# Adjacency aggregation with residual and layer norm on 8 cores: one early input block moves from SyncE's DMA queue to ScalarE's

## The chip, the cores and the metric

The kernel runs on the 8 cores of one Trainium2 chip. Every core runs the same program on its own 512 rows of the output and reads its own copy of the operands from memory; the cores don't talk to each other. The metric is the device time in microseconds of the slowest core, as a median of runs. PE stands for TensorE's matmuls, PEld for its weight loads, DVE for VectorE, ACT for ScalarE, POOL for GpSimd, SP for SyncE; SPq is SyncE issuing a DMA.

## What is computed

All in fp32, with x (4096 x 512), adj (4096 x 4096), a weight (512 x 512) and a bias (512):

```python
def reference(x, adj, weight, bias):
    output = jnp.matmul(adj, jnp.matmul(x, weight)) + bias
    return layernorm(x + output, axis=-1, eps=1e-05)   # no scale, no shift
```

## The kernel before

Each core first sums agg = x^T adj^T for its 512 rows over all 4096 nodes, and then multiplies agg by the weight. A block is 128 nodes: 128 partitions of 512 columns of x beside 512 columns of the core's transposed adjacency, 256 KB each. For accuracy each operand is split into a high part (rounded to fp32r) and a low part (operand less high part), and every product is three matmuls: high by high, high by low, low by high.

The 32 blocks come as 20 pieces. Blocks 0 to 3 are the opening: x and adjacency are transferred separately, and ScalarE rounds x (L308) while VectorE rounds the adjacency (L421) and makes both low parts (L397). TensorE takes an opening block in three groups of four matmuls: high by high (L566) once both high parts are there, then low x (L569), then low adjacency (L572). Blocks 4 to 7 are single pieces of 512 KB, and the rest are 12 doubles of 1 MB; ScalarE makes their high parts (L325, L323), VectorE their low parts (L397), TensorE the matmuls (L535 to L537). Seven of the doubles use a product scheme with seven instead of eight products, for which VectorE also makes sums (L406 to L415) whose parts are split too (L317, L397).

All input transfers are issued by SyncE in piece order into its one queue: x of block 0 (L260), adjacency of block 0 (L261), x of block 1 (L260), and so on up to the adjacency of block 3, then the singles (L263) and doubles (L265). Later doubles wait until an older piece's low parts are made, because the raw buffer holds 10 blocks; blocks 0 to 9 go without a wait. Each x of the opening has a semaphore of its own (`opening_x_landed`), and its adjacency has `landed`. TensorE bridges the time until block 0 with 20 matmuls on a constant (L559). ScalarE starts with a small activation that makes the one table load happen (L303), then waits for x of block 0 (L307).

Of the kernel before, what the change touches and what calls it, by code (L numbers as in the profile page):

```python
# [34 lines left out]
DMA = 16  # L35


OPENING = 2 * KB
SINGLES = 4 * KB
SEVEN = "SWSSWWSWWWWS"  # L40
KINDS = "O" * OPENING + "s" * (SINGLES - OPENING) + SEVEN
PIECES = [(b, b + 1) for b in range(SINGLES)] + [(b, b + KB) for b in range(SINGLES, BLOCKS, KB)]
COLUMNS = {"O": 4, "s": 4, "S": 8, "W": 14}
X, ADJ = 0, 1
# [13 lines left out]
assert len(KINDS) == len(PIECES) and FBLOCKS == TILES == 2 * KB and FEATURES == ROWS  # L58
assert KINDS[SINGLES] == KINDS[LAST_PIECE] == "S"

# [25 lines left out]
def piece_of(block):  # L86

    return next(i for i, (first, behind) in enumerate(PIECES) if first <= block < behind)


def build_program():
# [8 lines left out]

    opening_blocks = operands[0:OPENING * P].rearrange("p (s j) -> (p s) j", s=2).rearrange(
        "(k s p) (h c) -> p k s h c", s=2, p=P, c=HALF)
    single_blocks = operands[OPENING * P:SINGLES * P].rearrange("(k p) (q c) -> p k q c", p=P, c=HALF)
    double_blocks = operands[SINGLES * P:].rearrange("(n p b) j -> n p (b j)", p=P, b=KB).rearrange(
        "n p (q c) -> p n q c", c=HALF)
# [4 lines left out]
    with ExitStack() as ctx:  # L110
# [3 lines left out]
        def sem(name):  # L114
            return ctx.enter_context(nc.semaphore(name))
# [35 lines left out]

        opening_x_landed = [sem(f"opening_x_landed{i}") for i in range(OPENING)]
        landed = [sem(f"landed{i}") for i in range(len(PIECES))]
# [66 lines left out]
        def raw_quarters(i, first, behind, step=1):  # L220

            return raw[:, raw_first(i) + first:raw_first(i) + behind:step]

        def raw_piece(i):

            return raw_quarters(i, 0, COLUMNS["s" if i < SINGLES else "S"])

        def raw_x(i):

            return raw_quarters(i, 0, 2)  # L230

        def raw_adj(i):

            return raw_quarters(i, 2, 4)
# [12 lines left out]
        @block.sync  # L247
        def _(sp):
            for i, (first, behind) in enumerate(PIECES):
                if behind > RAW_BLOCKS:  # L250

                    before = piece_of(behind - 1 - RAW_BLOCKS)
                    if before < OPENING:
                        sp.wait_ge(adj_lo_ready, before + 1)
                    else:
                        sp.wait_ge(lo_ready, before - OPENING + 1)
                    if KINDS[before] == "W":
                        sp.wait_ge(crossed_ready, SEVENTHS.index(before) + 1)
                if i < OPENING:
                    sp.dma_start(raw_x(i), opening_blocks[:, i, X]).then_inc(opening_x_landed[i], DMA)  # L260
                    sp.dma_start(raw_adj(i), opening_blocks[:, i, ADJ]).then_inc(landed[i], DMA)  # L261
                elif i < SINGLES:
                    sp.dma_start(raw_piece(i), single_blocks[:, i - OPENING]).then_inc(landed[i], DMA)  # L263
                else:
                    sp.dma_start(raw_piece(i), double_blocks[:, i - SINGLES]).then_inc(landed[i], DMA)  # L265
                if i == WEIGHT_LOADED:
                    sp.dma_start(w_raw[:], weight_blocks).then_inc(weight_landed, DMA)
            sp.dma_start(bias_all[:], bias.unsqueeze(0).to_broadcast([P, FEATURES])).then_inc(bias_landed, DMA)
            sp.dma_start(residual[:], x_tiles).then_inc(rows_landed, DMA)
            sp.dma_start(eye_raw[:], identity).then_inc(eye_landed, DMA)  # L270

            for t in range(TILES):

                if t < 2:
                    sp.wait_ge(normalized, t + 1)
                elif t == 2:
                    sp.wait_ge(third_normalized, 1)
                else:
                    sp.wait_ge(left_normalized, 1)
                    sp.wait_ge(right_normalized, 1)  # L280
                sp.dma_start(out_tiles[:, t], normal[:, t]).then_inc(stored, DMA)
            sp.wait_ge(stored, TILES * DMA)
# [17 lines left out]
        def _(act):  # L300

            act.wait_ge(exponent_ready, 1)
            nc.scalar.activation(table_warm[:], exponent[:], ACT.Square).then_inc(table_loaded, 1)  # L303

            for i, kind in enumerate(KINDS):
                if kind == "O":
# [376 lines left out]
```

## Time and profile before

| | us |
|---|---|
| median of 3 runs (lowest to highest) | 109.01 (108.86 to 109.73) |
| the profiled execution | 109.06 |
| its span on the slowest core, core 0 | 107.4 |
| spans of the other cores | 106.2 to 107.1 |
| outside that span (109.06 - 107.4) | 1.66 |
| TensorE busy on core 0 | 100.5 (94%) |
| VectorE busy on core 0 | 83.5 (78%) |
| ScalarE busy on core 0 | 57.4 (53%) |

Times in the rows are microseconds from the start of a core's span. A busy TensorE isn't TensorE at its peak, since its matmuls are pipelined and their ends are modelled. The idle time in brackets behind a row is that of its engine just before the row, with what ended it.

### The profile page before, as it was taken

To read this page: it belongs to the slowest core of one execution; us is meant where nothing else is said; L and a number is where in the kernel's file an instruction comes from. 1 tells how busy PE (TensorE), PEld (TensorE's weight loads), DVE (VectorE), ACT (ScalarE), POOL (GpSimd) and SP (SyncE) were. 2 spreads that over 40 slices of the span, in tenths; PEclk is the share of its full clock that TensorE was granted. 3 is DMA by queue.
4 is the path that set the end of the run, shared out by engine and by line. 5 is a ranking of instruction groups with operands and counts; after the bars stand their busy time and mean duration, and the time that the engine had idled before them with its cause. 6 is when DMAs were issued, how large, how long until landed. Compare 5 with 4: busy or idle time off the path is not lost.

```text
span 107.4 us, 1721 instructions; the slowest of 8 cores (106.2 to 107.4 us)
## 1 busy us (share of the span) xinstructions
PE 100.5 (94%) x592; PEld 88.1 (82%) x592; DVE 83.5 (78%) x103; ACT 57.4 (53%) x72; POOL 7.4 (7%) x12
## 2 busy tenths in 40 slices
PE   5997997999999999999999999999999999999930
PEld 4666885888888998888999889999999988688920
DVE  0328908907989999999999999999999989853430
ACT  5222138455189606696209690897999404635531
POOL 0000000000000000000000000000000296002130
PEclk9999999999999999999999999999999999999999
DMA  2979889999999999999979980000000000000252
GB/s 44 200 259 333 284 291 372 311 348 345 329 323 348 329 308 311 313 357 333 308 259 342 251 271 2 0 0 0 6 0 0 0 0 0 0 3 0 104 193 100
DMA packets 5384, 20.36 MB, mean 189 GB/s; under 512 B 512, under 2 KB 640, under 8 KB 3840
## 3 DMA queue, kind: packets, MB, share of 16 engines
q1 hardware_dynamic: 5376, 20.25, 58.3%
q8 instruction: 5, 0.08, 0.3%
q14 instruction: 3, 0.02, 0.1%
HBM read 19.20 MB, written 1.05 MB: 188 GB/s over the span
## 4 chain that ended last, share of the span: by engine, by line
PE 79%; DMA 10%; SPq 3%; ACT 2%; DVE 1%; issue 1%; POOLq 1%; ACTq 0%; DVEq 0%
PE agg L535 17%; PE agg L537 17%; PE agg L536 17%; DMA raw<-operands 10%; PE acc L537 6%; PE acc L536 6%; PE acc L535 6%; PE acc L618 3%; PE acc L612 3%; PE acc L613 3%; SPq L261 2%; SPq L260 2%; DVE lo L397 1%; ACT hi L325 1%; POOLq L110 1%
## 5 line engine op out<-in xcount | busy, mean ns | idle before, releaser
L397 DVE TENSOR_TENSOR lo<-raw,hi 128x512 fp32r<-128x512 f32 (+3 forms) x24 | 33.6, 1420 | 6.6 <-ACT hi L325 6.4
L535 PE MATMUL agg<-hi 128*128 128x512 f32 (+1 forms) x98 | 33.8, 345 | 0.6 <-DVE lo L397 0.6
L536 PE MATMUL agg<-lo,hi 128*128 128x512 f32 (+1 forms) x98 | 33.7, 344 | 0.0
L537 PE MATMUL agg<-hi,lo 128*128 128x512 f32 (+1 forms) x98 | 33.7, 344 | 0.0
L317 ACT ACTIVATE hi<-sums 128x2048 fp32r<-128x2048 f32 x7 | 13.4, 1920 | 18.1 <-DVE sums L415 18.1
L535 PEld LDWEIGHTS agg<-hi 128*128 128x128 f32 x98 | 18.6, 190 | 3.0 <-issue 1.0
L537 PEld LDWEIGHTS agg<-hi,lo 128*128 128x128 f32 x98 | 18.6, 190 | 2.2
L536 PEld LDWEIGHTS agg<-lo,hi 128*128 128x128 f32 x98 | 18.6, 190 | 2.1
L325 ACT ACTIVATE hi<-raw 128x2048 fp32r<-128x2048 f32 (+1 forms) x9 | 13.7, 1528 | 7.3 <-DMA raw<-operands 7.2
L397 DVE TENSOR_TENSOR lo<-sums,hi 128x2048 fp32r<-128x2048 f32 x7 | 16.0, 2286 | 0.4 <-ACT hi L317 0.4
L537 PE MATMUL acc<-hi,lo 128*128 128x256 f32 x56 | 15.8, 283 | 0.0
L536 PE MATMUL acc<-lo,hi 128*128 128x256 f32 x56 | 15.8, 283 | 0.0
L535 PE MATMUL acc<-hi 128*128 128x256 f32 x56 | 15.8, 283 | 0.0
L323 ACT ACTIVATE hi<-raw 128x1536 fp32r<-128x1536 f32 x7 | 10.3, 1476 | 2.0 <-DMA raw<-operands 1.1
L292 POOL TENSOR_TENSOR residual<-residual,bias_all 128x512 f32<-128x512 f32 x4 | 5.0, 1290 | 84.6 <-DVE w_lo L446 84.6
L536 PEld LDWEIGHTS acc<-lo,hi 128*128 128x128 f32 x56 | 10.7, 192 | 0.1
L535 PEld LDWEIGHTS acc<-hi 128*128 128x128 f32 x56 | 10.7, 192 | 0.1
L537 PEld LDWEIGHTS acc<-hi,lo 128*128 128x128 f32 x56 | 10.7, 192 | 0.0
L353 ACT ACTIVATE hi<-w_raw 128x512 fp32r<-128x512 f32 (+1 forms) x5 | 2.7, 547 | 6.6 <-DVE w_raw L481 6.6
L421 DVE CAST hi<-raw 128x512 fp32r<-128x512 f32 x4 | 1.7, 427 | 5.6 <-DMA raw<-operands 5.5
L612 PE MATMUL acc<-w_hi,hi 128*128 128x512 f32 (+1 forms) x16 | 5.8, 363 | 0.0
L613 PE MATMUL acc<-w_lo,hi 128*128 128x512 f32 (+1 forms) x16 | 5.8, 363 | 0.0
(68 smaller groups left out, 110.4 us busy)
## 6 DMA issues: line engine op xcount, KB each, us to landing
raw<-operands SPq DMA_DIRECT2D x12, 1024.0 KB, 10.8
raw<-operands SPq DMA_DIRECT2D x8, 256.0 KB, 5.8
raw<-operands SPq DMA_DIRECT2D x4, 512.0 KB, 11.1
w_raw<-weight SPq DMA_DIRECT2D x1, 1024.0 KB, 11.6
residual<-x_rows SPq DMA_DIRECT2D x1, 1024.0 KB, 10.1
out<-sums SPq DMA_DIRECT2D x4, 256.0 KB, 2.1
bias_all<-bias SPq DMA_DIRECT2D x1, 256.0 KB, 7.3
eye_raw<-identity SPq DMA_DIRECT2D x1, 64.0 KB, 10.3
```

The costliest lines, as they stand in the source:

```text
L292: nc.gpsimd.tensor_tensor(residual[:, t], residual[:, t], bias_all[:], ALU.add).then_inc(residual_ready, 1)
L317: nc.scalar.activation(quarters(hi, i - 1, 6, 14), sums[:, w % 2], ACT.Copy).then_inc(sums_hi_ready, 1)
L323: nc.scalar.activation(quarters(hi, i, 0, 6), raw_quarters(i, 1, 7), ACT.Copy).then_inc(hi_ready, 1)
L325: nc.scalar.activation(quarters(hi, i, 0, COLUMNS[kind]), raw_piece(i), ACT.Copy).then_inc(hi_ready, 1)
L353: nc.scalar.activation(agg_hi[:, f, rows], joined[:, f, rows], ACT.Copy).then_inc(agg_hi_ready, 1)
L397: return nc.vector.tensor_tensor(destination, source, high.bitcast(FP32), ALU.subtract)
L535: nc.tensor.matmul(target, left_hi, right_hi, start=start, stop=False)
L536: nc.tensor.matmul(target, left_hi, right_lo, start=False, stop=False)
L537: return nc.tensor.matmul(target, left_lo, right_hi, start=False, stop=stop)
L612: nc.tensor.matmul(target, agg_hi[:, f, cuts[t]], w_hi[:, f, columns], start=f == 0 and j != right, stop=False)
L613: nc.tensor.matmul(target, agg_hi[:, f, cuts[t]], w_lo[:, f, columns], start=False, stop=False)
L618: return nc.tensor.matmul(target, agg_lo[:, f, cuts[t]], w_hi[:, f, columns], start=False, stop=f == FBLOCKS - 1)
```

## The change

SyncE's loop over the pieces leaves out block 1. Before it issues block 2 it waits until x of block 0 has landed. ScalarE issues the two transfers of block 1, x and adjacency, right behind the activation that loads its table; their semaphores, sources and destinations are the same, and ScalarE's own wait for x of block 0 comes after them. Nothing else is changed.

```diff
 OPENING = 2 * KB
+OTHER_QUEUE = 1
 SINGLES = 4 * KB
...
                 if i < OPENING:
+                    if i == OTHER_QUEUE:
+                        continue
+                    if i == OTHER_QUEUE + 1:
+                        sp.wait_ge(opening_x_landed[0], DMA)
                     sp.dma_start(raw_x(i), opening_blocks[:, i, X]).then_inc(opening_x_landed[i], DMA)
                     sp.dma_start(raw_adj(i), opening_blocks[:, i, ADJ]).then_inc(landed[i], DMA)
...
             act.wait_ge(exponent_ready, 1)
             nc.scalar.activation(table_warm[:], exponent[:], ACT.Square).then_inc(table_loaded, 1)
+            act.dma_start(raw_x(OTHER_QUEUE), opening_blocks[:, OTHER_QUEUE, X]).then_inc(opening_x_landed[OTHER_QUEUE], DMA)
+            act.dma_start(raw_adj(OTHER_QUEUE), opening_blocks[:, OTHER_QUEUE, ADJ]).then_inc(landed[OTHER_QUEUE], DMA)
```

## Rows read from the trace of the kernel before

**Rows 1.** Spans and mean granted TensorE clock of three of the cores.

```profile
core 0: 107.4 us, clock 0.998
core 1: 106.2 us, clock 0.995
core 2: 107.1 us, clock 0.995
```

**Rows 2.** Grouped lines, core 0: busy us, mean ns, idle before and releaser.

```profile
L535 PE MATMUL agg<-hi 128*128 128x512 f32 (+1 forms) x98 | 33.8, 345 | 0.6 <-DVE lo L397 0.6
```

**Rows 3.** Chain of waits, core 0: start us, length us, what.

```profile
4.82 10.24 DMA raw<-operands
...
17.68 0.47 PE agg L535
```

**Rows 4.** Timeline of core 0's first 9 us: start, length, instruction, idle before.

```profile
1.07 0.38 SPq L260 DMA_DIRECT2D raw<-operands  x1
...
1.28 1.28 ACT L303 ACT_TABLE_LOAD   x1 [1.28 <-DVE exponent L393]
1.51 0.42 SPq L261 DMA_DIRECT2D raw<-operands  x1
...
2.58 0.20 ACT L303 ACTIVATE table_warm<-exponent 128x1 f32<-128x1 f32 x1
...
4.07 0.63 ACT L308 ACTIVATE hi<-raw 128x512 fp32r<-128x512 f32 x1 [1.29 <-DMA raw<-operands]
...
4.46 0.43 DVE L421 CAST hi<-raw 128x512 fp32r<-128x512 f32 x1 [3.26 <-DMA raw<-operands]
4.80 1.29 DVE L397 TENSOR_TENSOR lo<-raw,hi 128x512 fp32r<-128x512 f32 x2
4.82 2.71 SPq L263 DMA_DIRECT2D raw<-operands  x4
...
5.03 1.16 PE L566 MATMUL agg<-hi 128*128 128x512 f32 x4
...
7.13 0.63 ACT L308 ACTIVATE hi<-raw 128x512 fp32r<-128x512 f32 x1 [2.44 <-DMA raw<-operands]
...
8.65 0.71 PE L566 MATMUL agg<-hi 128*128 128x512 f32 x2 [0.64 <-DVE hi L421]
```

**Rows 5.** Windows of half a microsecond, core 0; last columns PEclk, DMA share, GB/s.

```profile
2.00:2.50 0.50, 0.50 (x4) 0.36 (x3) 0.00 (x0) 0.50 (x1) 0.00 (x0) 1.00 0.90 188
2.50:3.00 0.50, 0.50 (x5) 0.31 (x3) 0.00 (x0) 0.27 (x2) 0.00 (x0) 1.00 0.79 254
3.00:3.50 0.50, 0.50 (x4) 0.37 (x3) 0.00 (x0) 0.00 (x0) 0.00 (x0) 1.00 0.81 291
3.50:4.00 0.50, 0.50 (x4) 0.35 (x3) 0.00 (x0) 0.00 (x0) 0.00 (x0) 1.00 0.92 328
...
5.00:5.50 0.50, 0.50 (x4) 0.46 (x3) 0.50 (x2) 0.00 (x0) 0.00 (x0) 1.00 0.00 0
```

**Rows 6.** Timeline of core 2, TensorE, from block 0 to block 4.

```profile
5.60 1.80 PE L566 MATMUL agg<-hi 128*128 128x512 f32 x4
...
8.16 1.08 PE L572 MATMUL agg<-lo,hi 128*128 128x512 f32 x4
9.35 1.17 PE L566 MATMUL agg<-hi 128*128 128x512 f32 x4
...
17.63 0.39 PE L535 MATMUL agg<-hi 128*128 128x512 f32 x1
```

**Rows 7.** Timeline of core 1, TensorE, block 0's and block 4's first matmuls.

```profile
5.44 1.48 PE L566 MATMUL agg<-hi 128*128 128x512 f32 x4
...
16.84 0.39 PE L535 MATMUL agg<-hi 128*128 128x512 f32 x1
```

**Rows 8.** Timelines of core 0, VectorE and TensorE, late in the run.

```profile
73.89 2.29 DVE L397 TENSOR_TENSOR lo<-sums,hi 128x2048 fp32r<-128x2048 f32 x1
...
77.11 0.28 PE L535 MATMUL acc<-hi 128*128 128x256 f32 x1
```

## Prediction

> **What bounds the kernel now.** I read the spans of the cores first: the slowest, core 0, takes 107.4 us, core 1 106.2, core 2 107.1 [rows 1]. The profiled execution took 109.06 us, 1.66 more than that span; the runs' median is 109.01, so a sum against 109.06 can be read as one against the median.
>
> Next, which waits hold TensorE up. In the grouped lines its first kind of matmul of the main loop (L535) has 0.6 us of idle time over all 98 of its instructions, put down to the subtraction that makes a low part (L397) [rows 2]. The chain of waits says where: block 4's transfer, issued at 4.82, ends 10.24 later at 15.06, is split, and TensorE takes it up at 17.68 [rows 3]. From there on TensorE waits for nothing, so a core's end is the start of its first L535 plus a tail: 107.4 - 17.68 = 89.72 on core 0, 106.2 - 16.84 = 89.36 on core 1, 107.1 - 17.63 = 89.47 on core 2 [rows 1, 4, 6, 7]. The question is only when the first L535 starts on the worst core.
>
> That start is the later of two things. One is the moment when block 4 is ready. The other is the start of block 0's matmuls (L566) plus four blocks without a gap: 16.84 - 5.44 = 11.40 us on core 1, which had no wait in between [rows 7]. On core 2 it is 17.63 - 5.60 = 12.03, and of that a gap ahead of block 1: its three groups follow at 0.92, so after 8.16 block 1 could have begun at 9.08 and began at 9.35, 0.27 late. So core 2 needs 11.76 without a gap; its first four matmuls took 1.80 against 1.16 on core 0 [rows 4, 6].
>
> Block 0 starts 0.57 after its adjacency has landed: VectorE rounds it at 4.46, TensorE starts at 5.03 [rows 4]. Its x, landed by 4.07, isn't the last to come. After 4.46 nothing lands until x of block 1 at 7.13, and in the middle of that the DMA engines move 0 GB/s for the half microsecond from 5.0 [rows 4, 5]. A piece of 256 KB (0.262 MB) takes 0.9 us at 291 GB/s, so of the 2.67 us between the two landings some 1.8 are this pause. It costs core 0 its wait of 0.64 ahead of block 1 [rows 4].
>
> A second chain runs close behind: VectorE ends one low part of the late seven-product pieces at 73.89 + 2.29 = 76.18, and TensorE uses it at 77.11 [rows 8]. So on core 0 later landings cost nothing up to 0.93 us, and an earlier start of TensorE alone is worth at most 0.93.
>
> **The change, part by part.** *SyncE's two issues go away and it waits for block 0's x.* Queued behind this wait are the loads of blocks 2 and 3, all later ones, weight, bias, rows and identity. Its issues follow at (4.82 - 1.51)/7 = 0.47 us. Released at 4.07 it issues four pieces and reaches block 4 at 4.07 + 1.9 = 5.95 instead of 4.82, 1.1 us later. I cost that at nothing: block 4 took 10.24 us from issue to landing [rows 3], while the first transfer's bytes came within 0.9 to 1.4 us of its issue at 1.07 [rows 4, 5], so some 9 of the 10 us are queueing. The cover is gone where the queues run dry: block 2's bytes come 1.0 us after 4.07, and until then block 1's 0.52 MB (1.6 us at 328 GB/s) must still be moving. If they are not, the gap lands on block 4 and, past 0.93 us, on the second chain.
>
> *ScalarE issues two transfers.* Each takes 0.38 to 0.43 us on SyncE [rows 4], 0.86 together. ScalarE is idle from 2.78 to its first split at 4.07 [rows 4], so this is hidden with 0.43 to spare; with no cover it would be late by at most 0.86, and block 0 waits for its adjacency 0.39 longer than for its x anyway.
>
> *When does x of block 1 leave?* In the old program it is SyncE's third issue, at about 1.95. Now it stands behind the table load in ScalarE's program, which can mean two things. If ScalarE first finishes, it leaves at 2.58 + 0.20 = 2.78; if the instruction stream is read on while the engine works, at about 1.3, when the table load starts [rows 4]. No row shows a transfer issued by ScalarE. The nearest row is VectorE's: the subtraction at 4.80 starts before the rounding ends (4.46 + 0.43 = 4.89) although a semaphore wait (L422) stands between them [rows 4], so that wait was taken while the engine still worked. I take 1.3 as likelier; 2.78 stays as a rival. The Trainium skill's Perfetto Trace Analysis, section Sequencer Loop, says that a sequencer pushes an engine instruction into a queue, where it waits, and carries out control instructions itself. By that rule the table load holds no transfer back, and the change's "behind" is one of program text only; the row on VectorE agrees, and no run here shows it for a table load.
>
> *What two queues do to block 0's adjacency.* Alone in SyncE's queue, x and adjacency of block 0 are moved by 4.0: the half-microseconds from 2.0 carry 188, 254, 291 and 328 GB/s, 0.53 MB [rows 5]. With ScalarE's queue fed from 1.3, its bytes start at about 2.35 and, shared evenly, SyncE's 0.07 MB moved until then leave 0.46 MB, during which 0.91 MB must move in all: 0.98 MB, of which 0.53 by 4.0 and 0.45 at 328 GB/s, so 5.4, 1.4 us later. If ScalarE's first issue has to wait out SyncE's first (0.4 us), sharing starts at 2.75 with 0.16 MB done, 0.89 MB in all, 5.1: 1.1 us later. If the queues don't share, 0. I take 1.2 us, near the sharing end, since nothing in the program ranks the queues. The Trainium skill's DMA: Bandwidth & Descriptors, section Queues, rings and completion order, has each DMA engine take turns between the queues that have work, packet by packet. By it the delay is the full 1.1 to 1.4; the trace before has one data queue and can't show it.
>
> *The sum.* On core 2, block 0 starts at 5.60 + 1.2 = 6.80. By then block 1 is there (its share of the 0.98 MB), so four blocks follow without a gap: 6.80 + 11.40 = 18.20, or 18.56 with core 2's own 11.76. Plus 89.47 that is 107.67 to 108.03, and with 1.66 outside the span 109.3 to 109.7. I take 109.5, +0.4 us. Most of the 1.2 us vanishes because TensorE would have waited later anyway: core 0, 5.03 + 1.2 + 11.4 = 17.63, is not late at all. The bounds: no sharing, 109.1; 1.4 us, 7.0 + 11.76 + 89.47 + 1.66 = 109.9.
>
> **The rivals.** *It does as it says: ScalarE issues at 2.78.* Bytes of block 1 come from 3.8, as block 0's end at 4.0: block 0 is untouched, nothing runs dry, and block 2, coming from 5.1, takes some turns from block 1's adjacency, half of the 0.5 us until 5.6. Time 109.0 (108.7 to 109.6). For it: ScalarE's 1.28 us of table load is a long step; against it, the row on VectorE.
>
> *The pause falls on block 0's adjacency: slower.* The pause comes today with the third piece, after 0.53 MB, when block 0 is through. If ScalarE's queue takes turns from about 2.35, only half of those bytes are block 0's and the adjacency stands in the pause. Then block 0 starts 0.5 us (the empty window) to 1.8 us (the landing gap) later still: core 2 at 7.3 to 8.6, and with 11.76, 89.47 and 1.66 that is 110.2 to 111.5; I take 110.8. It decides from the point where the adjacency's last bytes come after the pause's start. For it: by my own sum they end at 5.1 to 5.4. Against it: if the pause belongs to SyncE's long queue or to block 1's data, it need not stop block 0's.
>
> *The second queue fills the pause: faster.* If the pause is one queue's, block 1 moves through it and block 4 comes sooner. Block 0 isn't faster, so core 2 loses only its 0.27: 17.36 + 89.47 + 1.66 = 108.5. With an adjacency that lands at core 0's 4.46 (start at 5.03) it is 107.9. I take 108.4. Core 0, at most 0.93 better, ends below that. For it: the engines stand empty with three issues queued. Against it: it needs ScalarE's queue not to delay block 0.
>
> **How the numbers follow.** Chances: forecast 0.38, ScalarE late 0.27, pause on block 0 0.20, pause filled 0.15. About 1% (1.09 us: 107.97 to 110.15) is what a measurement here can tell from no change. Slower by more: the pause case, and a little of the forecast's upper tail, 0.23. Faster by more: the far end of the last case, 0.06. Within 1%: 0.71. The range from 108.2 to 110.9 leaves out about the lower half of the filled pause (0.07) and nearly the upper half of the pause case (0.09).
>
> **What would show it.** ScalarE's two issues stand in the timeline at about 1.3 and 1.75, overlapping its table load, or after 2.78. VectorE's first rounding (L421) on core 0 moves from 4.46 to about 5.7; the second, of block 1, follows closely, and L566's later waits are gone. The first L535 on the worst core is at about 18.2 to 18.6 and the tail keeps its 89.4 to 89.7. The forecast is wrong if the first L421 hasn't moved, if it comes after 6.5 (the pause on it), if the tail grows (VectorE's chain, fed later, took over), or if the half microsecond of 0 GB/s is gone.

## The result, and the profile after

The kernel became slower: a median of 112.38 us (111.53 to 113.06) against 108.97 (108.86 to 109.73) for the kernel before beside it, a ratio of 1.029 with a 95% interval of 1.026 to 1.033. This ratio and those below are of the executions in which no die of the chip was slowed. The profiled execution took 113.06 us, 1.66 more than its slowest core's span, as before. All lines behind the edit have moved by 5 to 7: L421 of before is L428, L566 is L573, L535 is L542.

The spans of the cores come first, three of them as in [rows 1]:

```profile
core 0: 109.6 us, clock 0.974
core 1: 111.4 us, clock 0.962
core 2: 106.8 us, clock 1.000
```

Core 1 has become the slowest, and core 2 is faster than it was (107.1). The mean granted clock has fallen on cores 0 and 1 and not on core 2. Both differences between the cores are the subject of what follows. (The mean doesn't tell everything: core 4 took 110.8 us at 0.992.)

The timeline of core 1 (start, length, instruction, idle time before it) answers to [rows 4, 7]:

```profile
1.06 0.38 SPq L265 DMA_DIRECT2D raw<-operands  x1
...
1.28 1.28 ACT L308 ACT_TABLE_LOAD   x1 [1.28 <-DVE exponent L400]
1.34 0.41 ACTq L309 DMA_DIRECT2D raw<-operands  x1
1.50 0.42 SPq L266 DMA_DIRECT2D raw<-operands  x1
1.78 0.45 ACTq L310 DMA_DIRECT2D raw<-operands  x1
...
3.81 0.33 SPq L265 DMA_DIRECT2D raw<-operands  x1
3.81 0.63 ACT L315 ACTIVATE hi<-raw 128x512 fp32r<-128x512 f32 x1 [1.04 <-DMA raw<-operands]
...
4.74 0.63 ACT L315 ACTIVATE hi<-raw 128x512 fp32r<-128x512 f32 x1 [0.29 <-DMA raw<-operands]
...
7.58 0.43 DVE L428 CAST hi<-raw 128x512 fp32r<-128x512 f32 x1 [6.38 <-DMA raw<-operands]
...
8.15 2.04 PE L573 MATMUL agg<-hi 128*128 128x512 f32 x4 [3.26 <-DVE hi L428]
...
9.99 1.91 PE L576 MATMUL agg<-hi,lo 128*128 128x512 f32 x4
...
14.76 1.07 PE L576 MATMUL agg<-hi,lo 128*128 128x512 f32 x4
...
22.01 0.39 PE L542 MATMUL agg<-hi 128*128 128x512 f32 x1
```

Three things are to be seen. ScalarE issues at 1.34 and 1.78, inside its table load of 1.28 to 2.56. X of block 0 is there at 3.81 and x of block 1 at 4.74, but the adjacency of block 0, issued second of all by SyncE, lands only at 7.58. And TensorE, idle for 3.26 us, then needs 2.04 us for four matmuls that take 1.16 at their best [rows 4], and 1.91 for the next four, while the same form takes 1.07 at 14.76.

The sum closes with the tail that the prediction used. The worst first L542 is 22.01, against 17.68 [rows 3], 4.33 later; the tail is 111.4 - 22.01 = 89.39 against 89.72, 0.33 shorter; 4.0 us, as between the two profiled executions (113.06 and 109.06). Core 1's own start moved by 22.01 - 16.84 = 5.17 us, in two parts: block 0 begins 8.15 - 5.44 = 2.71 later, and blocks 0 to 3 take 13.86 instead of 11.40, 2.46 more [rows 7].

Where the first part comes from is in the windows of core 1 (busy time of PE, PEld, DVE, ACT and POOL, then the granted clock, the DMA share and GB/s), as in [rows 5]:

```profile
4.00:4.50 0.50, 0.50 (x6) 0.42 (x4) 0.00 (x0) 0.44 (x1) 0.00 (x0) 1.00 1.28 373
4.50:5.00 0.50, 0.40 (x4) 0.10 (x1) 0.00 (x0) 0.26 (x1) 0.00 (x0) 1.00 1.99 209
5.00:5.50 0.50, 0.00 (x0) 0.00 (x0) 0.00 (x0) 0.37 (x1) 0.00 (x0) 1.00 0.52 66
5.50:6.00 0.50, 0.00 (x0) 0.00 (x0) 0.00 (x0) 0.00 (x0) 0.00 (x0) 1.00 1.10 131
6.00:6.50 0.50, 0.00 (x0) 0.00 (x0) 0.00 (x0) 0.00 (x0) 0.00 (x0) 1.00 0.21 82
...
8.00:9.00 1.00, 0.85 (x2) 0.78 (x3) 1.00 (x3) 0.45 (x1) 0.00 (x0) 0.50 1.07 389
...
13.00:14.00 1.00, 1.00 (x4) 0.81 (x3) 0.82 (x2) 0.66 (x1) 0.00 (x0) 0.50 1.28 246
...
15.00:16.00 1.00, 1.00 (x6) 0.84 (x5) 0.98 (x2) 0.65 (x1) 0.00 (x0) 1.00 0.85 246
```

The pause of [rows 5] is still there. On this core it is thin traffic rather than none: from 5.0 to 6.5 only (66 + 131 + 82) x 0.5 us = 0.14 MB move, which at 328 GB/s is 0.43 us of work in 1.5. So about 1.1 us is lost, and this time with the adjacency of block 0 unfinished. The second part is in the clock column: 0.50, which is 1.2 of 2.4 GHz, from the first matmul after the idle time until about 14 us.

The column can't be read without the durations beside it. The warm-up matmuls of core 1 and core 4 (ns: lowest, median, highest):

```profile
L566 PE MATMUL acc<-const-bfloat16-1.0 x20: 272/421/421, 1.1 to 4.6; 128*128 128x256 bf16 x20
...
L566 PE MATMUL acc<-const-bfloat16-1.0 x20: 372/421/421, 1.1 to 5.1; 128*128 128x256 bf16 x20
```

Core 1's warm-up starts at 421 ns a matmul and reaches 272, so the clock rose in it, and later fell. Core 4's never gets under 372: its clock had not risen yet, and the first four matmuls of block 0 take 2.04 us as well, until the rate doubles at about 13 us. The column reads 1.00 all that time, as it does over the 421 ns of core 1, so before the first rise it says nothing. On cores 0, 1, 3, 5 and 6 the clock fell (0.50 from between 7.5 and 8.8 to between 11.1 and 14.3); on cores 4 and 7 it rose late.

Who was served ahead of the adjacency is in the DMA view of core 1, first for 3 to 4 us (queue: packets, MB, share; q1 is SyncE's, q10 ScalarE's):

```profile
q10 hardware_dynamic: 137, 0.25, 69.0%
q1 hardware_dynamic: 59, 0.10, 27.3%
```

Before 3 us ScalarE's queue has moved 3 packets only. In the microsecond shown, in which the old program finished block 0, it moved two and a half times the bytes of SyncE's. From 4 to 5 us SyncE's leads:

```profile
q10 hardware_dynamic: 50, 0.10, 95.6%
q1 hardware_dynamic: 106, 0.19, 67.9%
```

So by 5.0 SyncE's queue has moved 0.21 + 0.10 + 0.19 = 0.50 MB (the last packets may be block 2's), block 0 is 0.52, and yet the adjacency lands only at 7.58. It lands with its last share. In the packet records a transfer of 256 KB is 128 packets of 2 KB and 16 of 4 bytes. I read the 16 as the ends of the shares of the 16 DMA engines, since on every core of both kernels VectorE's rounding follows the last of them by 0.40 to 0.78 us. On core 1 eleven of the adjacency's 16 come at 4.45 to 4.63, four at 5.39 to 5.47 and the last at 6.84; in the old program all 16 come at 4.03 to 4.32. So eleven shares came 0.3 to 0.4 us later, beside the bytes of block 1, and the rest of the delay is a wait for shares caught in the pause. In it single packets of 2 KB, which mostly take 0.08 us, last 0.6 to 1.8 us, in both queues. Cores 5 and 7 look alike (10 and 14 shares by 4.9, the last at 6.59 and 6.90); on cores 0, 3, 4 and 6 no share ends before 5.5, and the two causes can't be told apart so plainly.

Core 2 is the control within the same run. Its timeline:

```profile
5.78 0.43 DVE L428 CAST hi<-raw 128x512 fp32r<-128x512 f32 x1 [4.58 <-DMA raw<-operands]
...
6.35 1.16 PE L573 MATMUL agg<-hi 128*128 128x512 f32 x4 [1.27 <-DVE hi L428]
...
17.34 0.39 PE L542 MATMUL agg<-hi 128*128 128x512 f32 x1
```

Here the traffic was thin for a quarter of a microsecond at 4.50 (115 GB/s) and stopped only in the one at 6.25 (0 GB/s). The adjacency was through by then, and block 0 began only 0.75 us later than before [rows 6]. TensorE was idle for 1.27 us, the clock stayed at 1.00, and the blocks followed without a gap in 17.34 - 6.35 = 10.99 us. That core gained 0.3 us by the change. On the seven others block 0 began at 7.60 to 8.15 and four blocks took 12.57 to 13.86 us.

### The profile page after: what moved, and what is told of

It is laid out like the page before. It is cut to its first block, busy times and chain, and to the rows that moved or that the text cites. A ratio compares the mean times of both kernels' runs of the same rounds, so it can differ in the third digit from the quotient of the medians.

```text
span 111.4 us, 1722 instructions; the slowest of 8 cores (106.8 to 111.4 us)
## 1 busy us (share of the span) xinstructions
PE 102.5 (92%) x592; PEld 90.5 (81%) x592; DVE 83.1 (75%) x103; ACT 57.7 (52%) x72; POOL 7.4 (7%) x12
## 4 chain that ended last, share of the span: by engine, by line
PE 89%; DMA 5%; ACT 1%; DVE 1%; issue 1%; POOLq 1%; SPq 0%; DVEq 0%; ACTq 0%
PE agg L542 16%; PE agg L544 16%; PE agg L543 16%; PE acc L544 6%; PE acc L543 6%; PE acc L542 6%; DMA raw<-operands 5%; PE agg L573 5%; PE agg L579 4%; PE agg L576 4%; PE acc L625 3%; PE acc L619 3%; PE acc L620 3%; POOLq L111 1%; PE agg L625 0%
## 5 line engine op out<-in xcount | busy, mean ns | idle before, releaser
L542 PE MATMUL agg<-hi 128*128 128x512 f32 (+1 forms) x98 | 33.7, 344 | 0.0
L543 PE MATMUL agg<-lo,hi 128*128 128x512 f32 (+1 forms) x98 | 33.7, 344 | 0.0
L543 PEld LDWEIGHTS agg<-lo,hi 128*128 128x128 f32 x98 | 18.6, 190 | 2.1
L542 PEld LDWEIGHTS agg<-hi 128*128 128x128 f32 x98 | 18.6, 190 | 2.1
L543 PE MATMUL acc<-lo,hi 128*128 128x256 f32 x56 | 15.8, 283 | 0.0
L542 PE MATMUL acc<-hi 128*128 128x256 f32 x56 | 15.8, 283 | 0.0
L543 PEld LDWEIGHTS acc<-lo,hi 128*128 128x128 f32 x56 | 10.7, 192 | 0.1
L542 PEld LDWEIGHTS acc<-hi 128*128 128x128 f32 x56 | 10.7, 192 | 0.1
L573 PE MATMUL agg<-hi 128*128 128x512 f32 x16 | 5.7, 490 | 3.3 <-DVE hi L428 3.3
L573 PEld LDWEIGHTS agg<-hi 128*128 128x128 f32 x16 | 3.9, 249 | 4.4 <-issue 3.5
L428 DVE CAST hi<-raw 128x512 fp32r<-128x512 f32 x4 | 1.7, 421 | 6.4 <-DMA raw<-operands 6.4
```

The source lines that it names most:

```text
L542: nc.tensor.matmul(target, left_hi, right_hi, start=start, stop=False)
L543: nc.tensor.matmul(target, left_hi, right_lo, start=False, stop=False)
L573: nc.tensor.matmul(agg[:, f], cut(hi, i, 0, f), part(hi, i, 2, 4), start=i == 0, stop=False)
```

## The experiments

My theory after the traces: two separate losses, (a) the adjacency of block 0 shares the DMA engines with block 1 and so runs into the pause, and (b) the longer idle time that this gives TensorE costs clock. The rivals: SyncE's wait is to blame; the two issues cost ScalarE; the clock fell for a reason of its own; the pause belongs to block 1's data or to the queue. Line numbers differ by a few between the kernels. "After" stands for the changed kernel. Each ratio is against executions of the old program taken beside it, whose medians were 109.73 us for the first four experiments, 109.40 for the next four and 109.05 for the last two.

**Keep TensorE busy until the late adjacency comes.** After, with a longer warm-up:

```diff
-WARM_UP = 20
+WARM_UP = 36
```

> The changed kernel with 36 instead of 20 warm-up matmuls, so that TensorE stays busy until block 0's adjacency is there. Theory (two costs: block 0's adjacency lands 1.5 to 2.7 us later, and TensorE, idle for 2 to 3 us before it, then works for some 4 us at half the granted clock): the DMAs stay as they are, the granted clock is 1.00 from 8 us on, the first L542 on the worst core falls from 22.0 to about 19.1, time about 110 us. Rival (the late landing is the whole cost, the clock only accompanies it): no change, 112 us.

Measured: 110.35 us, 1.007 of the kernel before (1.005 to 1.009), so of the 2.9 points 2.2 are gone. Core 1's TensorE timeline:

```profile
8.21 1.16 PE L573 MATMUL agg<-hi 128*128 128x512 f32 x4 [1.12 <-DVE hi L428]
9.21 1.09 PE L576 MATMUL agg<-hi,lo 128*128 128x512 f32 x4
...
19.21 0.39 PE L542 MATMUL agg<-hi 128*128 128x512 f32 x1
```

Block 0 starts as late as in the changed kernel (8.21 against 8.15), yet four blocks take 19.21 - 8.21 = 11.00 us instead of 13.86; on all cores it is 10.98 to 11.02. The transfers are as late as before (adjacency at 6.35 to 7.64 over the cores). The warm-up now reaches 272 or 273 ns on every core, and the clock column stays at 1.00. So (b) is a loss of its own, 2.2 points, and (a) alone leaves 0.7.

**Make ScalarE's issues really wait for the table load.** After, with a wait ahead of them:

```diff
+            act.wait_ge(table_loaded, 1)
             act.dma_start(raw_x(OTHER_QUEUE), opening_blocks[:, OTHER_QUEUE, X]).then_inc(opening_x_landed[OTHER_QUEUE], DMA)
```

> The changed kernel, but ScalarE waits for its warming activation's own semaphore before it issues block 1, so that its issues really come after 2.78 us. Theory (ScalarE's early issue at 1.34 takes turns with block 0): block 0's adjacency lands at 4.4 to 5.2 again, the first L542 is at 16.8 to 17.7, time 108.5 to 109.5. Rival (a second queue or SyncE's wait costs by itself): 110 us or more.

Measured: 110.17 us, 1.005 (1.001 to 1.009). Core 1's timeline:

```profile
2.86 0.38 ACTq L310 DMA_DIRECT2D raw<-operands  x1
...
4.75 0.43 DVE L429 CAST hi<-raw 128x512 fp32r<-128x512 f32 x1 [3.55 <-DMA raw<-operands]
...
5.32 1.29 PE L574 MATMUL agg<-hi 128*128 128x512 f32 x4
...
9.45 0.93 PE L574 MATMUL agg<-hi 128*128 128x512 f32 x3 [1.02 <-DVE hi L429]
...
18.57 0.39 PE L543 MATMUL agg<-hi 128*128 128x512 f32 x1
```

With the same transfers in the same two queues, issued 1.5 us later, the adjacency lands at 4.57 to 5.70 over the cores, close to the 4.45 to 5.16 of before, and the clock loss is gone. Now block 1 waits, 0.27 to 1.53 us over the cores, which the expectation didn't have: its bytes start only at 4.07 to 4.33 and run into the pause. The first L543 is at 17.22 to 18.79 instead of the 16.8 to 17.7 expected, and the time is above the 108.5 to 109.5. This is what the change says it does, and it gains nothing.

**SyncE's wait alone**, in the old program:

```diff
                 if i < OPENING:
+                    if i == 2:
+                        sp.wait_ge(opening_x_landed[0], DMA)
                     sp.dma_start(raw_x(i), opening_blocks[:, i, X]).then_inc(opening_x_landed[i], DMA)
```

> The kernel before with SyncE's wait alone: SyncE issues blocks 0 and 1 and goes on to block 2 when block 0's x has landed; ScalarE issues nothing. Theory: the wait is hidden, 108.6 to 109.4. Rival (SyncE's late issues of blocks 2 to 9 cost): 110 us or more, with the gap in front of block 2 or 4.

Measured: 109.38 us, 0.999 (0.994 to 1.003). The adjacency lands at 4.63 to 5.40, and block 2's first issue is at 4.31 on core 7, the slowest. The wait costs nothing that these executions can tell.

**ScalarE's issues alone**, that is after without SyncE's wait:

```diff
-                    if i == OTHER_QUEUE + 1:
-                        sp.wait_ge(opening_x_landed[0], DMA)
```

> The changed kernel without SyncE's wait: ScalarE issues block 1 at 1.34, SyncE issues blocks 0, 2, 3 and on without stopping. Theory (the early second queue is the cost): 112 us as with both, within 1 us; block 0's adjacency still lands after 5.5. Rival (SyncE's wait is the cost): 109 us.

Measured: 112.88 us, 1.031 (1.026 to 1.036), the whole loss. Core 6's timeline:

```profile
1.34 0.41 ACTq L307 DMA_DIRECT2D raw<-operands  x1
...
7.95 0.43 DVE L426 CAST hi<-raw 128x512 fp32r<-128x512 f32 x1 [6.75 <-DMA raw<-operands]
...
8.52 2.05 PE L571 MATMUL agg<-hi 128*128 128x512 f32 x4 [2.99 <-DVE hi L426]
...
21.99 0.39 PE L540 MATMUL agg<-hi 128*128 128x512 f32 x1
```

The same picture as in the changed kernel: a late adjacency, then half rate (on this core, as on core 4 there, the warm-up hadn't raised the clock). SyncE's wait is out as a cause, together with the experiment before it. ScalarE isn't held up by its two issues either: in the changed kernel core 1 rounds x of block 0 at 3.81, when only the adjacency is missing.

**Is the pause tied to block 1's data?** The old program, with block 1 loaded from block 0's addresses:

```diff
+SOURCE = [0, 0, 2, 3]
...
-                    sp.dma_start(raw_x(i), opening_blocks[:, i, X]).then_inc(opening_x_landed[i], DMA)
-                    sp.dma_start(raw_adj(i), opening_blocks[:, i, ADJ]).then_inc(landed[i], DMA)
+                    sp.dma_start(raw_x(i), opening_blocks[:, SOURCE[i], X]).then_inc(opening_x_landed[i], DMA)
+                    sp.dma_start(raw_adj(i), opening_blocks[:, SOURCE[i], ADJ]).then_inc(landed[i], DMA)
```

> The kernel before with block 1's two transfers reading block 0's bytes again (block 1's part of the sum is replaced by block 0's); same queue, sizes and order. If the pause of the DMA engines at 4 to 6 us belongs to block 1's addresses, x of block 1 lands near 5.2 instead of 5.5 to 7.5 and no quarter microsecond is empty. If it belongs to the time or to the number of bytes moved, it stays: an empty stretch between 4.2 and 6 us on most cores, x of block 1 at 5.5 to 7.5.

Measured in one execution: 109.39 us. X of block 1 lands at 5.47 to 8.12 over the cores. The windows of core 3 have the pause where it was:

```profile
5.00:5.50 0.50, 0.12 (x2) 0.00 (x0) 0.25 (x1) 0.03 (x1) 0.00 (x0) 1.00 0.73 12
5.50:6.00 0.50, 0.18 (x1) 0.21 (x2) 0.50 (x2) 0.50 (x1) 0.00 (x0) 1.00 0.00 0
```

So block 1's addresses are not its cause.

**The price of the half rate without any late transfer.** The old program with a shorter warm-up:

```diff
-WARM_UP = 20
+WARM_UP = 8
```

> The kernel before with 8 instead of 20 warm-up matmuls, so that TensorE is idle for some 2 us before block 0, as in the changed kernel, while every transfer stays where it was. Theory (the idle stretch itself costs clock): block 0 starts at 5.0 to 5.7 as before, the granted clock shows 0.5 for some us after it, blocks 0 to 3 take 12.5 to 14 us instead of 11.4 to 12.6, time 110 to 111 us. Rival (no cost of its own): 109 us.

Measured: 110.47 us, 1.009 (1.005 to 1.012). Core 4's TensorE timeline:

```profile
1.10 1.87 PE L559 MATMUL acc<-const-bfloat16-1.0 128*128 128x256 bf16 x8 [1.10 <-PEq L92]
5.77 2.04 PE L566 MATMUL agg<-hi 128*128 128x512 f32 x4 [2.81 <-DVE hi L421]
7.62 1.91 PE L569 MATMUL agg<-hi,lo 128*128 128x512 f32 x4
...
19.64 0.39 PE L535 MATMUL agg<-hi 128*128 128x512 f32 x1
```

Block 0 comes about as in the old program (5.05 to 6.05 over the cores), TensorE is idle for 2.09 to 3.08 us ahead of it, and then runs at the same 2.04 and 1.91 us for four: 13.87 us for four blocks here, 12.31 to 13.88 over the cores. So the half rate needs no second queue. The clock column, however, reads 1.00 from 4 to 12 us on all eight cores, against the 0.50 expected, and the warm-up tells why:

```profile
L559 PE MATMUL acc<-const-bfloat16-1.0 x8: 372/418/418, 1.1 to 2.5; 128*128 128x256 bf16 x8
```

Eight matmuls never raised the clock on any core (lowest 370 to 373 ns). This run therefore prices a block 0 at the half rate; it is the case of cores 4 and 7 of the changed kernel, and doesn't show that idle time makes a risen clock fall. It costs less than in the changed kernel; part of the reason is that the old program's wait ahead of block 1 is gone here on every core.

**Does the old program itself lose clock?** The same with more warm-up:

```diff
-WARM_UP = 20
+WARM_UP = 24
```

> The kernel before with 24 instead of 20 warm-up matmuls, which reach to about 5.5 to 6.3. Theory: the four first matmuls of block 0, slower on five of the eight cores, run at full rate; the worst core is held by landings of blocks 1 to 4 and gains little: 108.6 to 109.2 us. Rival: the warm-up overshoots block 0 and delays it, 109.3 to 109.8.

Measured: 109.32 us, 1.000 (0.998 to 1.003). Block 0 starts at 5.81 to 6.04, held up by the longer warm-up, and block 1 still waits (0.89 us on core 7). That is the rival's delay, and its number by the median, and no loss by the ratio. The first four matmuls take 1.16 to 1.37 us, against up to 1.88 in the old program, so not quite the full rate on every core. More warm-up is worth something only where block 0 is late, and on its own gains nothing.

**Does the pause move with the stream?** The old program, with SyncE held until the table is loaded:

```diff
+            sp.wait_ge(table_loaded, 1)
             for i, (first, behind) in enumerate(PIECES):
```

> The kernel before with SyncE's first transfer held until ScalarE's warming activation is done, so that the whole stream of transfers starts 1.7 to 1.8 us later. If the pause goes with the bytes moved or the time since the first transfer, it moves too, to 6 to 7.5 us, behind 0.5 to 0.8 MB. If it stands at a time of the execution (4.2 to 5.8 us), it now comes behind less than 0.4 MB and holds block 0 itself; then block 0 starts after 8 us.

Measured in one execution: 112.25 us. The first issue is at 2.87, 1.8 us later than the old 1.07. Two windows of core 0:

```profile
5.00:5.50 0.50, 0.50 (x3) 0.05 (x1) 0.00 (x0) 0.00 (x0) 0.00 (x0) 1.00 1.05 356
...
7.00:7.50 0.50, 0.04 (x1) 0.07 (x1) 0.50 (x2) 0.00 (x0) 0.00 (x0) 1.00 0.00 0
```

At 5.0, where the old program stands empty, 356 GB/s move, and the empty window has gone to 7.0. Over all kernels and cores here, the first quarter of a microsecond under 100 GB/s starts 2.7 to 4.9 us behind the first issue, on most 3 to 4, and behind 0.4 to 1.1 MB, so neither a moment of the run nor one number of bytes fixes it. The loss of time is again a late block 0 (6.94 to 7.57) and, on the worst core, a slow one (13.79 us for four blocks).

**Half the dose: only x of block 1 by ScalarE.** In the old program:

```diff
+OTHER_QUEUE = 1
...
+                    if i == OTHER_QUEUE:
+                        sp.wait_ge(opening_x_landed[0], DMA)
+                    else:
+                        sp.dma_start(raw_x(i), opening_blocks[:, i, X]).then_inc(opening_x_landed[i], DMA)
...
+            act.dma_start(raw_x(OTHER_QUEUE), opening_blocks[:, OTHER_QUEUE, X]).then_inc(opening_x_landed[OTHER_QUEUE], DMA)
```

> The changed kernel with half the dose: ScalarE issues x of block 1 alone at 1.34; its adjacency goes back to SyncE, behind the wait for block 0's x. Theory (block 0's adjacency has to take turns with whatever the other queue holds, and is then caught by the pause): with 256 KB less beside it, the adjacency ends by about 4.8 and lands at 4.8 to 5.8 on most cores, ahead of the pause; block 0 at 5.4 to 6.4, time 109 to 110.3. Rival (any early transfer of ScalarE costs the same): 112 us.

Measured: 111.77 us, 1.024 (1.017 to 1.030), a miss. Half the foreign bytes were enough: on core 0 the adjacency lands at 7.11 and four blocks take 21.49 - 7.69 = 13.80. Core 1 escaped (landed at 5.63, block 0 at 6.20, 11.00 us, span 106.7), as core 2 did in the changed kernel. The other landings lie between, at 6.26 to 7.18, and each of these seven cores then took 12.57 to 13.80 us for four blocks.

**Block 0 itself over two queues.** The old program, with only the adjacency of block 0 issued by ScalarE:

```diff
-                    sp.dma_start(raw_adj(i), opening_blocks[:, i, ADJ]).then_inc(landed[i], DMA)
+                    if i != OTHER_QUEUE:
+                        sp.dma_start(raw_adj(i), opening_blocks[:, i, ADJ]).then_inc(landed[i], DMA)
...
+            act.dma_start(raw_adj(OTHER_QUEUE), opening_blocks[:, OTHER_QUEUE, ADJ]).then_inc(landed[OTHER_QUEUE], DMA)
```

Here OTHER_QUEUE is 0.

> The kernel before with only block 0's adjacency moved to ScalarE's queue, behind the table load in program order; SyncE doesn't wait. Theory (two queues take turns): x and adjacency of block 0 land together, both near 4.3 to 4.8, x later than before and the adjacency no earlier unless SyncE's x of block 1 takes turns with it too; block 0 at 5.0 to 5.8, time 108.8 to 109.8. Rival (a second queue adds throughput): the adjacency lands 0.3 us or more before 4.4, block 0 at 4.7, time 108.5.

Measured: 111.07 us, 1.019 (1.016 to 1.023), a miss as well. Core 6's timeline:

```profile
1.34 0.41 ACTq L306 DMA_DIRECT2D raw<-operands  x1
...
4.10 0.63 ACT L311 ACTIVATE hi<-raw 128x512 fp32r<-128x512 f32 x1 [1.32 <-DMA raw<-operands]
...
6.86 0.43 DVE L424 CAST hi<-raw 128x512 fp32r<-128x512 f32 x1 [5.67 <-DMA raw<-operands]
...
7.44 2.04 PE L569 MATMUL agg<-hi 128*128 128x512 f32 x4 [1.91 <-DVE hi L424]
```

The adjacency is issued 0.17 us earlier than by SyncE (1.34 against 1.51) and lands 2.3 us later on this core than in the old program (6.86 against 4.59); over the cores it lands at 5.23 to 6.86. Turns with x of block 1 are not the reason: SyncE's queue moved 0.16, 0.11 and 0.02 MB in the microseconds from 2, 3 and 4 us, and 0.26 of these 0.29 are x of block 0. Twelve shares of the adjacency end at 4.30 to 4.69, some 0.4 us later than in the old program, and the last four, caught in the pause, at 6.32 to 6.46. So a delay of a few tenths seems to be enough for the pause to hit block 0.

None of these kernels is measurably faster than the old program.

## Why the prediction was wrong

**The bound and the sum held.** The end of every core is the first matmul of the main loop plus a tail, which was to stay within 89.4 to 89.7: 89.36 to 89.46 over the cores of the changed kernel. All the loss lies ahead of that matmul.

**ScalarE issues early: right.** At 1.34 and 1.78, in the middle of the table load; I had said 1.3 and 1.75. The Trainium skill's Perfetto Trace Analysis, section Sequencer Loop, has control instructions carried out by the sequencer while engine instructions wait in a queue; this trace agrees for a table load and a DMA issue (1.34 inside 1.28 to 2.56). What follows the issue was mis-sized: the first bytes of ScalarE's queue come at 2.98 to 3.33 over the cores, and not at 2.35. The rival with 0.27, ScalarE late, needs a wait, and with it the ratio is 1.005, the upper end of its 108.7 to 109.6; it had block 1 escape the pause, and block 1 waits 1.02 us on core 1.

**SyncE's wait at nothing: right**, 0.999 by itself, and the whole loss without it.

**"I take 1.2 us" for block 0's adjacency: the step that failed first.** Block 0 moved by 2.57 us on core 0, 2.71 on core 1 and 0.75 on core 2 (5.03 to 7.60, 5.44 to 8.15, 5.60 to 6.35). The term was all sharing and put the pause at nothing. I worked out that the last bytes would come at 5.1 to 5.4, saw that the pause starts at 5.0, and still put it behind block 0, because it had stood there in the old trace. On core 1 it is the other way round: sharing cost eleven of the 16 shares 0.3 to 0.4 us, and the pause held the last one until 6.84. The sum also took a landing from bytes and a mean rate, and a transfer is there only with its slowest share. The rival with 0.20, the pause on the adjacency, was the mechanism. Its price for this step, 7.3 to 8.6 for the start of block 0, was worked out for core 2 and holds the 8.15 of the worst core; its chance was too low, since my own sum spoke for it. The rival with 0.15, the second queue filling the pause, is out: the long packets are in both queues. The Trainium skill's DMA: Bandwidth & Descriptors, section Issuing engines are not separate DMA queues, says that transfers issued by different engines end up on the same 16 DMA engines and interleave. The two queues' rows of core 1 agree with that: 0.35 MB of ScalarE's beside 0.29 of SyncE's from 3 to 5 us, near the even sharing of my sum, though uneven in each microsecond.

**"Four blocks follow without a gap: 6.80 + 11.40": the step that failed second, on seven of the eight cores.** There was no gap, but they took 13.86 us on core 1, and 10.99 on core 2 alone. I had no term for the clock, neither in the forecast nor in the slow rival, which therefore ended at 111.5 instead of 112.4. The rows had a hint that I used as a mere duration: core 2's first four matmuls at 1.80 instead of 1.16 [rows 6]; its warm-up matmuls take 417 ns nearly to the end, so the clock was still down when block 0 came. The old program's warm-up ends as block 0 comes, so any delay of block 0 is idle time for TensorE. The term's size: 2.2 of the 2.9 points, by the longer warm-up; 0.9 points by the shorter warm-up in the old program. The first miss alone, 0.7 points, would have left the time inside the stated range; the missing clock term took it out.

**What would have shown it wrong** was named: a first L421 after 6.5. It came at 7.03 on core 0.

**What stays open:** what makes the pause. It isn't block 1's addresses, nor one queue's bytes, nor the moment of the run. It may depend on the time or the work since the first transfer, or on all eight cores reading at once; no run tells these apart. That the early second queue delays the adjacency is shown by the two kernels with parts of the edit in which it is fed at 1.34, against the one in which it is fed at 2.86. How much of the delay is turns and how much is pause is worked out and not shown by itself, as no run is without the pause: on core 1 about 1.1 us of pause by the bytes of the windows, and 2.2 by the ends of the shares (4.63 to 6.84).

## What to carry to other kernels

While the first operands of a kernel are under way, a second queue is no free lane: what it moves can come out of the transfer that everything waits for. Start it when the first block is nearly through (here that took the loss away and gained nothing), or leave one queue in order. Don't work out a landing from bytes and a mean rate alone: look for the last share. When an edit delays the end of a warm-up's cover, cost it twice, once as delay and once as slower matmuls behind it. And a pause seen behind a transfer need not belong to that place in the order: ask what will stand in it when the order changes.

## What the runs showed of the hardware

**TensorE's clock around the first block.** These kernels start at half rate: warm-up matmuls of 417 to 421 ns, and 272 to 274 once the clock has risen. In the changed kernel TensorE was idle for 2.20 to 3.26 us between warm-up and block 0 on seven cores. On five of them the granted clock, which had risen, fell to 0.50 and was back between 11.1 and 14.3 us; on the other two it had not risen before and did so at about 13. Four matmuls that ran wholly at the low level took 1.91 to 2.04 us, against 1.07 to 1.16 at the high one. With idle times of 1.27 us (core 2) and of up to 1.54 (longer warm-up) there was no loss. No one length of idle time divides the cases: core 3 of the late-start kernel kept its rate over 2.04 us, and core 7 of the kernel with half the dose lost it after 1.79. The clock column reads 1.00 until the first rise; the durations of one form are the safer reading.

**A pause of the DMA engines**, on most cores 3 to 4 us after the first issue, in all of these kernels: half a microsecond or more with 0 GB/s (core 0 of the old program), or 1.5 us with 66 to 131 GB/s (core 1 of the changed one), at a different moment on each core. In it packets of 2 KB that mostly take 0.08 us last 0.6 to 1.8 us (core 1).

**A transfer lands with its slowest share.** On core 1 eleven of the 16 shares of one transfer ended by 4.63 us, the last at 6.84.

**A table load holds back no DMA issue that stands behind it** in ScalarE's program: 1.34 against an end of 2.56. Its first bytes came 1.6 to 2.0 us after the issue, those of SyncE's first issue about 1.0 to 1.2 us after theirs.
